# x loaded behind the first words, the shared expert on fixed last tiles, and float8 units spread over the sent tiles

### What does this kernel compute?

```python
def _L0_ffn_ref(hidden, gate_w, gate_up_packed, gate_up_scales, down_packed, down_scales, shared_...):
    E, K, H, I, GS = (16, 4, 512, 384, 128)
    ...
    probs = jax.nn.softmax(x @ gate_w.T, axis=-1)
    vals, idx = jax.lax.top_k(probs, K)
    w = vals / jnp.sum(vals, axis=-1, keepdims=True)
    ...
    w_gu = dequant_fp4(gate_up_packed, gate_up_scales)
    act = swiglu(jnp.einsum('th,ehi->eti', x, w_gu))
    y_e = jnp.einsum('eti,eih->eth', act, w_d)
    out = jnp.einsum('te,eth->th', combine, y_e)
    act_s = swiglu(x @ dequant_fp4(shared_gate_up_packed, shared_gate_up_scales))
    out = out + act_s @ dequant_fp4(shared_down_packed, shared_down_scales)

def _qlinear(qx, scale_x, scale, W, idx, out_idx=None):      # layer 2, hidden 512, inner 1408
    Wr = W[:, idx]
    w_scale = jnp.max(jnp.abs(Wr), axis=1, keepdims=True) / FP8_MAX
    qw = _fp8(Wr / w_scale)
    ...
x = x + _L0_ffn_ref(mix0(x), ...)
x = x + _L1_ffn_ref(mix1(x), ...)     # 64 experts, top 8
x = x + _L2_ffn_ref(mix2(x), ...)     # float8
x = x + _L3_ffn_ref(mix3(x), ...)     # 64 experts, top 8
```

### What does the change do?

x is no longer loaded in the start stage but in the opening stage, between the loads of the gate-up words and of the down words; the first exponents come ahead of the sigmoids, and VectorE waits for the sigmoids at its first use of one. In layer 0 the shared expert always gets the last 16 tiles, in the order of the tokens; its rows are stored and fetched by plain transfers of SyncE, its slots are not filled with zeros, and tiles that no token uses go to expert 15. In layer 1's send stage the float8 units are dealt out as one a tile in the first four pairs of tiles, two a tile in the next three, and one a tile in the last pair.

```diff
@@ -214,6 +214,7 @@
         @block.sync
         def _(sp):
             gate_up.load(sp, 0)
+            sp.dma_start(xT[:, :], x_dram).then_inc(x_in, 16)
             down.load(sp, 0)
 
             def turn(i, count):
@@ -249,13 +250,14 @@
                 act.wait_ge(inverted, 2 * n + 1)
                 act.activation(rec[:, j, :], rec[:, j, :], ACT.Exp, scale=-1.0).then_inc(inverted, 1)
 
+            act.preload_act_table_set(LN_EXP)
+            exponents(0, 0)
             act.preload_act_table_set(SIGMOID)
             act.wait_ge(x_in, 16)
             with act.Fori(0, TILES) as n:
                 tile = bass.ds(n * SEQ, SEQ)
                 act.activation(hT[:, tile], xT[:, tile], ACT.Sigmoid).then_inc(sigmoids, 1)
             act.preload_act_table_set(LN_EXP)
-            exponents(0, 0)
 
             def turn(i, last=False):
                 exponents(i, 1)
@@ -372,7 +374,6 @@
             dve.memset(sign_mask[:, :].bitcast(mybir.dt.int16), 0x8080 - 0x10000).then_inc(masks, 1)
             dve.wait_ge(masks, 2)
             clip(0, 0)
-            dve.wait_ge(sigmoids, TILES)
 
             def turn(i, first=False, last=False):
                 gate_up.unpack(dve, i)
@@ -389,6 +390,8 @@
                 if not last:
                     clip(i + 1, 0)
                 make_tmp(i, 0)
+                if first:
+                    dve.wait_ge(sigmoids, TILES)
                 make_h(i, 0)
                 make_products(i, 1)
                 scan_num(i, 1)
@@ -560,6 +563,7 @@
         self.tiles = total if capacity else TOKENS * self.picks // tile + total
         self.slots = self.tiles * tile
         self.rows = self.slots + (tile if capacity else 0)
+        self.shared = self.slots - TOKENS if total > routed else None
         self.row = DIM + 1 + routed if capacity else DIM
 
 
@@ -778,6 +782,10 @@
             then(dve.tensor_scalar(whole[:, :], whole[:, :], r.tile.bit_length() - 1, None, ALU.logical_shift_right))
             then(dve.tensor_copy(tiles_of[:, :], whole[:, :]))
             then(dve.tensor_tensor_scan(ends[:, :], tiles_of[:, :], zero_e[:, :], 0.0, ALU.add, ALU.add))
+            if E > R:
+
+                dve.memset(ends[:, R - 1:R], float(r.tiles - TT))
+                then(dve.memset(ends[:, R:], float(r.tiles)))
             then(dve.tensor_tensor(base[:, :], ends[:, :], tiles_of[:, :], ALU.subtract))
             then(dve.tensor_scalar(base[:, :], base[:, :], float(r.tile), None, ALU.mult))
 
@@ -821,28 +829,35 @@
             then(dve.tensor_scalar(places[:, LAG:n_t + LAG, OLD_HOME], order_i[:, :], r.homes - 1, None, ALU.bitwise_and))
 
 
-def send_turns(eng, tile_work, side, side_turn, turns=None):
+def send_turns(eng, tile_work, side, side_turn):
 
 
     pairs = TT // 2
     if side is None:
         in_tiles(eng, tile_work, pairs)
         return
-
-    def both(i, third):
+    dense = pairs - 1
+    assert CT + 2 * (dense - CT) + 1 == side.TURNS
+
+    def with_down(i):
         for j in range(2):
             tile_work(i, j)
             side_turn(i, j, False)
-        if third:
-            side_turn(i, None, True)
-    both(0, True)
+        side_turn(i, None, True)
+
+    def with_four(i):
+        for j in range(2):
+            tile_work(i, j)
+            for k in range(2):
+                side_turn(2 * i - CT + j, k, False)
+    with_down(0)
     with eng.Fori(1, CT) as i:
-        both(i, True)
-    with eng.Fori(CT, pairs) as i:
-        both(i, False)
-    with eng.Fori(pairs, turns or side.TURNS) as i:
-        for j in range(2):
-            side_turn(i, j, False)
+        with_down(i)
+    with eng.Fori(CT, dense) as i:
+        with_four(i)
+    for j in range(2):
+        tile_work(dense, j)
+        side_turn(side.TURNS - 1, j, False)
 
 
 def send_stage(nc, name, r, dtype, hT, ident, slot_of, x_rows, beside=None):
@@ -855,15 +870,27 @@
         ps = [s.ps(f"ps{j}", [P, DIM]) for j in range(2)]
         staged_done, turned, kept, row_kept = (
             s.sem(n) for n in ("staged_done", "turned", "kept", "row_kept"))
-        sent = [s.sem(f"sent{j}") for j in range(2)]
+        sent, shared_sent = ([s.sem(f"{n}{j}") for j in range(2)] for n in ("sent", "shared_sent"))
         view = hT[:, :].rearrange("p (k n) -> p k n", k=CT)
         side = beside(s) if beside else None
         block = s.block()
 
-        if side:
-            @block.sync
-            def _(sp):
+        first = 0 if r.shared is None else 1
+
+        @block.sync
+        def _(sp):
+            if side:
                 side.sync(sp)
+
+            def tile_work(i, j):
+
+                n = 2 * i + j
+                sp.wait_ge(row_kept, n + 1)
+                sp.dma_start(x_rows[bass.ds(r.shared + n * P, P), :], rows[j][:, :]).then_inc(shared_sent[j], 16)
+            if first:
+                in_tiles(sp, tile_work, TT // 2)
+                for j in range(2):
+                    sp.wait_ge(shared_sent[j], 16 * TT // 2)
 
         @block.vector
         def _(dve):
@@ -877,7 +904,7 @@
                         dst = dst.rearrange("p (b s) -> p b s", b=BATCH)
                     last = dve.tensor_copy(dst, cols)
                 last.then_inc(staged_done, 1)
-                after(dve, sent[j], 16 * K * i)
+                after(dve, sent[j], 16 * (K - first) * i)
                 dve.tensor_copy(picked[j][:, :], slot_of[:, bass.ds(n, 1), :].rearrange("p t k -> p (t k)")).then_inc(kept, 1)
             if side:
                 side.begin_vector(dve)
@@ -899,7 +926,9 @@
         def _(act):
             def tile_work(i, j):
                 act.wait_ge(turned, 2 * i + j + 1)
-                after(act, sent[j], 16 * K * i)
+                after(act, sent[j], 16 * (K - first) * i)
+                if first:
+                    after(act, shared_sent[j], 16 * i)
                 act.activation(rows[j][:, :], ps[j][:, :], ACT.Copy).then_inc(row_kept, 1)
             send_turns(act, tile_work, side, lambda i, j, down: side.keep_down(act, i) if down else side.keep(act, i, j))
 
@@ -908,17 +937,19 @@
             def tile_work(i, j):
                 pool.wait_ge(row_kept, 2 * i + j + 1)
                 s.apart(pool, kept, 2 * i + j + 1)
-                for k in range(K):
+                for k in range(first, K):
                     off = bass.IndirectOffsetOnAxis(ap=picked[j][:, k:k + 1], axis=0)
                     pool.indirect_dma_start(x_rows, off, rows[j][:, :], None).then_inc(sent[j], 16)
 
             if side:
                 for j in range(2):
                     side.gather(pool, 0, j)
-            send_turns(pool, tile_work, side, lambda i, j, down: None if down else side.gather(pool, i + 1, j),
-                       side.TURNS - 1 if side else None)
+            def side_turn(i, j, down):
+                if not down and not (isinstance(i, int) and i + 1 == side.TURNS):
+                    side.gather(pool, i + 1, j)
+            send_turns(pool, tile_work, side, side_turn)
             for j in range(2):
-                pool.wait_ge(sent[j], 16 * K * TT // 2)
+                pool.wait_ge(sent[j], 16 * (K - first) * TT // 2)
 
 
 def fetch_stage(nc, name, r, xT, ident, slot_of, weight_of, y_rows):
@@ -930,16 +961,24 @@
         acc, total = [s.sb(f"acc{j}", [P, DIM]) for j in range(B)], [s.sb(f"total{j}", [P, DIM]) for j in range(B)]
         ps = [s.ps(f"ps{j}", [P, CT, P]) for j in range(2)]
         picks_ready, step, turned, added = (s.sem(n) for n in ("picks_ready", "step", "turned", "added"))
-        fetched = [s.sem(f"fetched{j}") for j in range(B)]
+        fetched, shared_in = ([s.sem(f"{n}{j}") for j in range(B)] for n in ("fetched", "shared_in"))
         view = xT[:, :].rearrange("p (k n) -> p k n", k=CT)
         block = s.block()
+
+        @block.sync
+        def _(sp):
+            def tile_work(i, j):
+                n = B * i + j
+                sp.wait_ge(picks_ready, n + 1)
+                sp.dma_start(got[j][:, 0, :], y_rows[bass.ds(r.shared + n * P, P), :]).then_inc(shared_in[j], 16)
+            in_tiles(sp, tile_work, TT // B, B)
 
         @block.gpsimd
         def _(pool):
             def tile_work(i, j):
 
                 s.apart(pool, picks_ready, B * i + j + 1)
-                for k in range(K):
+                for k in range(1, K):
                     pool.indirect_dma_start(got[j][:, k, :], None, y_rows,
                                             bass.IndirectOffsetOnAxis(ap=picked[j][:, k:k + 1], axis=0)).then_inc(fetched[j], 16)
             in_tiles(pool, tile_work, TT // B, B)
@@ -964,8 +1003,9 @@
 
             def tile(i, j, more):
                 n = B * i + j
-                dve.wait_ge(fetched[j], 16 * K * (i + 1))
+                dve.wait_ge(shared_in[j], 16 * (i + 1))
                 dve.tensor_scalar(acc[j][:, :], got[j][:, 0, :], w[j][:, 0:1], None, ALU.mult).then_inc(step, 1)
+                dve.wait_ge(fetched[j], 16 * (K - 1) * (i + 1))
                 for k in range(1, K):
```

(8 more changed lines are left out.)

### What does the profiler show before the change?

One profiled execution on the slowest core, in us unless ns is written; L12 is line 12 of the kernel. 1 busy time (PEld: TensorE's weight loads), 2 busy tenths in 40 slices (PEclk: granted clock), 3 DMA queues, 4 the chain that ended last, 5 costly groups with the idle time before them and its releaser, 6 DMA issues. The chain is left out here.

```text
span 3357.2 us, 45624 instructions
## 1 busy us (share of the span) xinstructions
PE 2214.6 (66%) x8917; PEld 1142.6 (34%) x8936; DVE 2074.2 (62%) x3354; ACT 1231.0 (37%) x2532; POOL 1516.3 (45%) x1778
## 2 busy tenths in 40 slices
PE   2444521999999999814111288888566766559996
PEld 0111110555555555412110144444233333323332
DVE  6999620888888888665774355656377677611111
ACT  2111001444444444301010277777566666311111
POOL 0000035665665656472277266667625454222332
PEclk8666655999999999956555599989778888779998
DMA  5666765575666755367433475554643231069996
GB/s 161 156 156 152 224 245 199 172 196 157 207 191 176 208 164 133 97 197 276 164 129 112 119 229 187 187 186 150 179 124 106 62 78 48 11 160 251 262 271 173
DMA packets 227936, 558.57 MB, mean 166 GB/s; under 512 B 73988, under 2 KB 99205, under 8 KB 220299
## 3 DMA queue, kind: packets, MB, share of 16 engines
q1 hardware_dynamic: 157915, 353.62, 35.1%
q0 software_dynamic: 63024, 191.40, 20.6%
q10 hardware_dynamic: 6912, 12.59, 1.0%
HBM read 636.95 MB, written 289.52 MB: 276 GB/s over the span
## 5 line engine op out<-in xcount | busy, mean ns | idle before, releaser
L1710 PE MATMUL tiles_ps_g<-tiles_wgu,tiles_xgT 128*128 (+1 forms) x2056 | 619.9, 438 | 27.6 <-ACT tiles_xgT L1757 13.2
L1729 PE MATMUL tiles_ps_y<-tiles_wd,tiles_midT 128*128 (+2 forms) x1222 | 514.9, 539 | 0.5
L1710 PEld LDWEIGHTS tiles_ps_g<-tiles_wgu,tiles_xgT 128*128 128x128 f32 (+2 forms) x2056 | 283.0, 144 | 226.1 <-issue 104.3
L2030 POOL TENSOR_TENSOR all_hT<-all_hT 128x512 f32<-128x512 f32 x192 | 326.2, 1709 | 55.9 <-DVE all_hT L1955 48.4
L1678 POOL DMA_DIRECT2D l_y_rows<-tiles_y x289 | 162.3, 562 | 297.0 <-DVE tiles_y L1832 276.7
L913 POOL DMA_INDIRECT l_x_rows<-send_rows,send_picked x208 | 212.8, 1023 | 138.9 <-DVE send_picked L881 75.9
L1710 PE MATMUL tiles_ps_u<-tiles_wgu,tiles_xgT 128*128 x776 | 266.1, 486 | 0.0
L1095 POOL DMA_INDIRECT l_x_rows<-chain_rows,chain_picks x128 | 133.0, 1039 | 273.6 <-DVE chain_run L1457 239.4
L1773 ACT ACTIVATE tiles_sil<-tiles_ps_g 128x384 f32<-128x384 f32 (+1 forms) x161 | 68.4, 425 | 490.6 <-PE tiles_ps_u L1710 315.3
L1729 PEld LDWEIGHTS tiles_ps_y<-tiles_wd,tiles_midT 128*128 128x128 f32 (+2 forms) x1222 | 170.5, 151 | 161.3 <-issue 136.0
L1663 POOL DMA_INDIRECT out_rows<-tiles_y,tiles_ids x64 | 92.0, 1438 | 258.5 <-DMA out_rows<-tiles_y,tiles_ids 215.0
(11 more groups left out here) (325 smaller groups left out, 4731.7 us busy)
## 6 DMA issues: line engine op xcount, KB each, us to landing
tiles_wgu<-l_gate_up SPq DMA_DIRECT2D x97, 1536.0 KB
tiles_wd<-l_down SPq DMA_DIRECT2D x97, 768.0 KB
tiles_wgu<-l_gate_up_bf SPq DMA_DIRECT2D x192, 384.0 KB
l_x_rows<-route_zeros SPq DMA_DIRECT2D x24, 2048.0 KB
tiles_wgu<-in_l_gate_up SPq DMA_DIRECT2D x64, 768.0 KB
tiles_wd<-l_down_bf SPq DMA_DIRECT2D x192, 192.0 KB
l_gate_up<-open_gate_up_out SPq DMA_DIRECT2D x68, 384.0 KB, 6.9
tiles_xg<-l_x_rows SPq DMA_DIRECT2D x97, 256.0 KB, 3.0
```

The costliest lines, as they stand in the source:

```text
L1710: last = pe.matmul(ps[b][:, 0:hi - lo], xgT[t.j][:, kt, :], home(wgu, at, kt)[:, lo:hi], start=kt == 0, stop=kt == CT - 1)
L1729: last = pe.matmul(ps_y[t.j % 2][:, :], midT[t.j][:, c, :], home(wd, at, c), start=c == 0, stop=c == IC - 1)
L2030: add = lambda a, b: pool.tensor_tensor(a, a, b, ALU.add).then_inc(self.sums, 1)
```

### How fast was the old version?

| What | us |
|---|---|
| median of 3 runs (3354.89 to 3363.59) | 3358.04 |
| the profiled execution: its own time | 3358.82 |
| the profiled execution: span | 3357.2 |
| PE busy, share of the span | 2214.6, 66% |
| VectorE (DVE) busy | 2074.2, 62% |
| GpSimd (POOL) busy | 1516.3, 45% |
| layer 0's send: first to last scatter issued | 465.6 to 566.6 |
| layer 0's fetch: first gather issued, VectorE's last add ends | 1423.9, 1539.5 |
| layer 0's fills: 13 transfers issued from | 389.7 |
| DMA share and rate, 430 to 440 us | 1.02, 431 GB/s |
| DMA share and rate, 440 to 450 us | 0.97, 410 GB/s |
| DMA share and rate, 450 to 455 us | 0.18, 38 GB/s |
| layer 0's list of experts: stored from, read back from | 440.0, 457.9 |

### Did it help?

The kernel now needs 2.3% less time.

The changed kernel took 3281.43 us (median of 4 runs, 3277.69 to 3283.54) beside 3359.26 us of the kernel before in the same comparison. The ratio is 0.9767, with a 95% interval of 0.975 to 0.9784: faster by 2.3%, or 78 us.

The account below looks back on a forecast made before the run. Five stages run one after another behind barriers, so their savings should add: 9, 6, 20, 15 and 30 us sum to 80, a little lost to transfers that meet. Predicted 3280 us, between 3264 and 3312, a 2.3% gain.

Parts of the forecast that it names:

- Layer 0's send: GpSimd issues 80 scatters, one every 1.27 us without a pause; sixteen go to the plain-transfer queue, saving 20 us.
- Layer 0's fetch: Four gathers need GpSimd about 5.1 us a tile, so VectorE sets the pace at about 5.75, not 6.44; saves 15 us.
- Layer 0's route: Expert list lands behind zero fills; two 2 MB fills less are 10 us, but VectorE's work ends at 450: 6 us.
- The opening: Without x ahead, factor loads land at 7.7 us, not 15.3, and first unpack skips the sigmoids; 9 us, queues shared.
- Layer 1's send: Units spread under GpSimd's issues, float8 tail gone, scales started while last rows are sent; stage ends near 1875, saving 30 us.
- The strongest case for a slower kernel: Units hold back layer 1's staged rows, 18 us a tile for six; x delays exponents 20 us; near 3375 us; slower 2%.
- the stages forecast at nothing: Layer 0's tile stage, layer 1's mix and route, and the rest after layer 1's send: forecast saving 0 us each.

### Why was the prediction right, and where a term was off?

The forecast was 3280 us; 3281.43 were measured. The main cause is that in three stages GpSimd's chain of indirect transfers, or what was strung behind it, set the end, and the change took issues or tail off it. These three stages gave 63.4 of the 76.8 us that the profiled execution lost. Moving the shared expert's rows with plain transfers gave 38.9 us (21.5 in layer 0's send, 17.4 in its fetch); with that part alone undone the kernel took 3319.78 us, 38 more than the changed one. Spreading the float8 units gave 24.5 in the trace; alone, in the kernel before, it made the kernel 19.5 us faster (ratio 0.9942, 0.9927 to 0.9957) and its stage 22.7 us shorter. Leaving out two fills gave 9.6 in its stage, and moving x 5.0. The long tile stage between them kept its 846 us.

Point by point, with the steps that missed:

- **Layer 0's send, forecast 20 us, measured 21.5.** The step was: GpSimd issues a scatter every 1.27 us without a pause, so sixteen fewer are 20 us. The rate stayed at 1.28 us with plain stores running beside it.
- **Layer 0's fetch, forecast 15 us, measured 17.4.** The step was that with four gathers a tile VectorE's own 5.75 us would set the pace instead of 6.44. It did, at 5.70 in the mean, and only the first tile still waited for a gather. The term was too small because 6.44 is the pace of the first tiles: before the change the wait for gathers grew from 0.7 to 1.6 us, and from the second tile to the last it was 15.3 us in all. When the fifth gather was given back, the wait behind each tile came back too (0.69 and 1.18 us in two tiles in turn), and the fetch took 118.4 us instead of 98.9.
- **Layer 0's route, forecast 6 us, measured 9.6.** The step "the list of experts lands behind the zero fills, and two fills less are 10 us" was right: counted from the router's load, the list landed at 71.9 us before and at 62.2 after, and at 71.7 with the two fills put back into the changed kernel, whose route then took 78.1 us again, as before. The term was mis-sized: I held the gain down to 6 because VectorE's own work ends 64 us into the stage. But before the change VectorE stood 9.2 us behind that work and waited for the list, so its own work left room for a gain of 9.2. In the changed kernel it was done at 60.8 already and waited 3.0. The list was also issued sooner, at 50.6 us and not 54.0. Most of that came without the change: with the units alone spread, and this stage as before, the list was issued at 51.5, and still landed at 71.9. The Trainium skill, "DMA: Bandwidth & Descriptors", section "Queues, rings and completion order", states that the increment of a semaphore lands only after every earlier write of that DMA engine. By that rule the list of 1 KB waits for the fills before it however early it is issued, and the three landings with thirteen fills (71.9, 71.9, 71.7) agree. TensorE, which feeds VectorE there, had a mean granted clock of 0.67 of full speed from 20 to 30 us into the stage in the profile of before, 0.83 in the changed kernel's and 1.00 with the units alone spread (0.50 is its level of 1.2 GHz, 1.00 that of 2.4 GHz; it had been busy for 9.5 of the ten us before in all three). That the clock made the issue earlier is an inference, and when a list issued at 54.0 would land behind eleven fills no run shows.
- **The opening, forecast 9 us, measured 5.0.** Two steps failed. The first was mis-sized: with x out of the way of the small loads I saw 12 us to gain before the first unpack, and took off 3 for x, the packed weight words and f sharing the queues. The small loads did come 8.3 us sooner, but the first tile of f, issued by GpSimd 0.7 us before SyncE issued x, now landed 12 us after its issue and not 5.8. With x held back until f had landed, f took 6 us again and the stage ended 5.1 us sooner, 10.1 ahead of before: x in flight beside these first loads cost more than the whole shortfall of 4.0. The same section of the Trainium skill says that a DMA engine goes round between the queues in turn, a packet at a time; here f, on another queue than x, was slowed but still landed 7 us ahead of x, as that would have it. The second step was read wrongly: that the first unpack waited for the sixteen sigmoids. With x loaded as early as before and that wait moved away, the unpack still started at 29.0 us, where it had been 28.8, now on the scales. So in the trace of before the sigmoids can have ended last by little, with the scales nearly as late behind them.
- **Layer 1's send, forecast 30 us, measured 24.5.** The mechanism was right: the tail of units went, and the scales start under the last rows. When the scales were held back until the rows had landed, the stage took 11.8 us longer. The size was off. I charged GpSimd six more gathers, 7.7 us; its last scatter came 12.7 us later in the stage (211.8 us after its start instead of 199.1). In the tiles with two units VectorE stages the next rows only behind both. ScalarE's rows of these tiles came 14.8 us apart, and GpSimd, which starts there with rows in hand, moved on every 13.5 us and not 12.7: over six tiles that is 5 us. Its waits for ScalarE's rows grew from 1.2 to 4.1 us and those for a gather's turn by about 2. The scales' way took 1.7 us more while scatters were in flight. This split of the shortfall is read from the traces, and no run isolates it. The strongest case for a slower kernel had these tiles at some 18 us each; it named the right place and was too large by 3 us a tile.

That the sum came out within 2 us is in part luck, because the errors cancel: 4.0 and 5.5 us too much in the opening and in layer 1's send, 1.5, 2.4 and 3.6 too little in the others, and 1.3 lost in the stages forecast at nothing.

### What carries over to other kernels?

Where GpSimd issues one indirect transfer after another without a pause, count its issues: every row set whose places are known ahead can go to another queue, and it brings the full price of an issue until the next engine's pace shows. A wait that ends last in a trace by a small margin hides the next one; before the wait is taken away, look for the transfers that were issued beside it. And a small transfer through HBM that must come back is worth a look of its own: here the column of scales, started under other work, gave twelve microseconds, and the list of experts, with two large fills less ahead of it, between nine and ten.

### What did the runs show of the hardware?

- A small store of 256 integers, issued behind large fills on the same queue, landed at a time that the fills set: 71.7 to 71.9 us into the stage with thirteen fills, whether it was issued at 51.2, 51.5 or 54.0, and 62.2 to 62.9 with eleven, in five kernels that issued it between 50.5 and 51.8. The DMA engines' share had fallen some 7 us earlier each time, as estimated from windows of 5 us in three of these kernels.
- In the same stage of the same code, from 20 to 30 us into it, TensorE was granted 0.67 of full speed in one execution and 1.00 in another, and the list that VectorE makes ready was issued 2.5 us apart.
- Even with little else in flight the way through HBM is long: the column of scales took 17.0 us from its issue to the read back in the kernel before and 17.3 with the rows already landed, and 18.7 under scatters.
- 4 MB of x, issued 0.7 us after a tile of 256 KB on another queue, made that tile land after 12 us instead of 6.
- GpSimd's scatter stayed at 1.28 us an issue with and without plain stores beside it.
